# First image: TensorE's five tap sums spread over three intervals, GpSimd adding into the ninth product

## The edit

TensorE's sum of tap 4 moves into the next block, between that block's tile 2 and its second broadcast (for the last block: into the first block of the second image). The tile 0 of the next block now stands ahead of taps 0 and 1; tap 2 follows the third broadcast, and tap 3 the tile 1 of the next block. GpSimd adds taps 5, 6 and 7 into LAST as soon as all products of the block are there, and adds LAST to ScalarE's copy at the end. ScalarE's copy of the sum, the pieces of the next image, the sums of the finished block and the signs stand in another order. GpSimd no longer adds the last part of the magnitudes, nor the three taps of a part: TensorE takes six pieces of them for each half in `sum_weights` (12 products with a vector of ones instead of 2), which moves to the second image's first block.

```diff
--- before.py
+++ after.py
@@ -390,24 +390,21 @@
 
             def sum_block_early(g, acc):
 
-                pool.wait_ge(last_ready, g + 1)
-                for i, k in enumerate(POOL_TAPS):
+                pool.wait_ge(prod_done, (g + 1) * TAPS)
+                for i, k in enumerate(POOL_TAPS[:-1]):
                     if g + i > 0:
                         pool.wait_ge(added, g * SUMS + i)
-                    pool.wait_ge(prod_done, g * TAPS + PRODUCED[k])
-                    pool.tensor_tensor(acc, acc, PROD[:, k, :, :] if k < SUMS else LAST, ALU.add
-                                       ).then_inc(added, 1 if i + 1 < len(POOL_TAPS) else SUMS - i)
+                    pool.tensor_tensor(LAST, LAST, PROD[:, k, :, :], ALU.add).then_inc(added, 1)
+                pool.wait_ge(added, g * SUMS + len(POOL_TAPS) - 1)
+                pool.wait_ge(last_ready, g + 1)
+                pool.tensor_tensor(acc, acc, LAST, ALU.add).then_inc(added, SUMS - len(POOL_TAPS) + 1)
 
             def sum_abs(i):
 
-                adds = [(WRAW[:, sign_part(0)], WRAW[:, sign_part(i)])]
-                if i == SIGN_PARTS - 1:
-                    adds += [(WRAW[:, 0:KT * P], WRAW[:, k * KT * P:(k + 1) * KT * P]) for k in range(1, PART_TAPS)]
                 pool.wait_ge(abs_ready, i + 1)
-                for m, (total, term) in enumerate(adds):
-                    if i + m > 1:
-                        pool.wait_ge(abs_added, i + m - 1)
-                    pool.tensor_tensor(total, total, term, ALU.add).then_inc(abs_added, 1)
+                if i > 1:
+                    pool.wait_ge(abs_added, i - 1)
+                pool.tensor_tensor(WRAW[:, sign_part(0)], WRAW[:, sign_part(0)], WRAW[:, sign_part(i)], ALU.add).then_inc(abs_added, 1)
 
             def step(im):
                 if not im.here:
@@ -419,9 +416,9 @@
                     if isinstance(n, int) and (n, j) == (1, 0):
                         pool.wait_ge(abs_summed, 1)
                     if early(g):
-                        if 1 < j <= SIGN_PARTS and g < NB:
-                            sum_abs(j - 1)
                         sum_block_early(g, acc)
+                        for i in {4: (1, 2), 5: (3, 4)}.get(j, ()):
+                            sum_abs(i)
                         continue
                     if later(n - 1):
                         pool.wait_ge(stored[j], (n - 1) * 16)
@@ -583,20 +580,19 @@
                 g, buf = n * NB + b, (parity + b) % 2
                 hidden(g, buf)
                 high(j, 2, (im.parity + j) % 2)
+                if j > 0:
+                    early_sum(j - 1, im.parity, j - 1)
+                high(g, 0, buf)
                 normalise(*norm_block(im, j))
-                if j < 4:
-                    x_piece(im.n + 1, 1 - im.parity, 2 * j)
-                high(g, 0, buf)
-                if j < 4:
-                    x_piece(im.n + 1, 1 - im.parity, 2 * j + 1)
-                if j >= 1:
-                    x1_piece(im.n, im.parity, j - 1)
+                for piece in ((0, 1, 2), (3, 4), (5,), (6, 7), (), (), ())[j]:
+                    x_piece(im.n + 1, 1 - im.parity, piece)
                 if j == 4:
                     root(0, im.n + 1)
                 high(g, 1, (buf + 1) % 2)
-                if j < SIGN_PARTS:
-                    signs(j)
-                early_sum(j, im.parity, j)
+                if j >= 1:
+                    x1_piece(im.n, im.parity, j - 1)
+                for i in ((), (), (0,), (), (1, 2), (3, 4), (5,))[j]:
+                    signs(i)
 
             def step(im):
                 for j in range(NB):
@@ -610,6 +606,8 @@
                         hidden(g, buf)
                     if im.here:
                         high(im.n * NB + j, 2, (im.parity + j) % 2)
+                    if j == 0 and second:
+                        early_sum(EARLY - 1, 1 - im.parity, NB - 1)
                     if im.before and j >= 1:
                         split(im.n - 1, 1 - im.parity, j if j > 1 else 0, 0)
                     if j == 0 and im.before and not second:
@@ -856,7 +854,7 @@
                         products(g, parity, j, 0)
                     if j == 2 and im.before:
                         low_half(n - 1, 1, 1)
-                    if isinstance(n, int) and (n, j) == (1, 0):
+                    if isinstance(n, int) and (n, j) == (1, 1):
                         channel_scales()
                     if j == 1 and im.before:
                         scale_and_bias(1, n - 1, 1 - parity)
@@ -1028,9 +1026,13 @@
             def sum_weights():
 
                 pe.wait_ge(ones_ready, 1)
-                pe.wait_ge(abs_added, SIGN_PARTS - 1 + PART_TAPS - 1)
+                pe.wait_ge(abs_added, SIGN_PARTS - 2)
+                pe.wait_ge(abs_ready, SIGN_PARTS)
+                pieces = [sign_part(i).start + k * KT * P for i in (0, SIGN_PARTS - 1) for k in range(PART_TAPS)]
                 for o in range(KT):
-                    ins = pe.matmul(PS[:, UP, o:o + 1], WRAW[:, P * o:P * (o + 1)], ONES[:, :], start=True, stop=True)
+                    for begin in pieces:
+                        ins = pe.matmul(PS[:, UP, o:o + 1], WRAW[:, begin + P * o:begin + P * (o + 1)], ONES[:, :],
+                                        start=begin == pieces[0], stop=begin == pieces[-1])
                 ins.then_inc(abs_summed, 1)
 
             def group_average(kind, n):
@@ -1077,20 +1079,21 @@
                     pe.wait_ge(chain[0], STEPS + 3)
                 hidden(n, b)
                 weight_tile(g, 2, buf)
-                keep_clock(4)
+                if g > 0:
+                    add_products(g - 1, 4)
+                else:
+                    keep_clock(4)
                 broadcast(g, buf, 1)
-                add_products(g, 0, 1)
+                keep_clock(2)
                 weight_tile(next_g, 0, next_buf)
-                add_products(g, 2)
                 if j == 4:
                     pe.wait_ge(t_ready, g + 2)
                     group_average(0, im.n + 1)
-                keep_clock(3)
+                add_products(g, 0, 1)
                 broadcast(g, buf, 2)
+                add_products(g, 2)
                 weight_tile(next_g, 1, next_buf)
-                add_products(g, 3, 4)
-                if j == NB - 1:
-                    sum_weights()
+                add_products(g, 3)
 
             def step(im):
                 n, parity = im.n, im.parity
@@ -1115,6 +1118,9 @@
                         convolve(c[0], c[2], 0, 6)
                     if im.here:
                         weight_tile(g, 2, buf)
+                    first = isinstance(n, int) and (n, j) == (1, 0)
+                    if first:
+                        add_products(EARLY - 1, 4)
                     if c:
                         convolve(c[0], c[2], 6, 18)
 
@@ -1124,6 +1130,8 @@
                         convolve(c[0], c[2], 18, 26)
                     if nxt:
                         weight_tile(next_g, 0, next_buf)
+                    if first:
+                        sum_weights()
                     if j == 4 and im.after:
                         pe.wait_ge(t_ready, g + 2)
                         group_average(0, n + 1)
```

## The computation

```python
def _L0_conv_ref(x, w1, gamma, beta, mean, var, w2, b2):      # x: (16, 256, 56, 56)
    t = einsum('bchw,oc->bohw', x, w1)                         # 64 hidden units
    t = relu(t * scale + (beta - mean * scale))                # scale = gamma / sqrt(var + eps)
    weight = einsum('bchw,oc->bohw', t, w2) + b2               # 9 taps x 16 groups, for every pixel
    patches = the 9 shifts (3x3, padded) of x, by 16 groups of 16 channels
    return (weight * patches).sum(over the 9 taps)

def _L1_conv_ref(x, w):
    scale = mean(abs(w)) of each output channel
    return conv3x3(x, scale * sign(w))                         # 256 -> 256 channels, padding 1

x = x + _L0_conv_ref(_gn(x), ...)      # _gn: group normalisation, 32 groups
x = x + _L1_conv_ref(_gn(x), w)
```

## Baseline

| | before |
|---|---|
| median of 3 runs | 2034.52 us (2034.41 to 2034.62) |
| profiled execution, its own time | 2033.95 us |
| span of the profile | 2032.1 us |
| busy over the span | PE 97%, DVE 89%, POOL 82%, ACT 61% |
| 50 to 60 us, busy of 10 us | PE 8.96, DVE 9.31, ACT 9.90, POOL 4.77; granted clock 1.00 |
| 140 to 150 us, busy of 10 us | PE 3.93, DVE 8.65, ACT 8.15, POOL 9.74; granted clock 0.50 |
| 170 to 180 us, busy of 10 us | PE 10.00, DVE 9.22, ACT 8.34, POOL 9.69; granted clock 1.00 |

### One profiled run, no edit

The page is one execution under the profiler, slowest core; times in us unless marked ns, Lnnn a source line. Parts: engine busy times, 40 slices in busy tenths (PEclk is TensorE's granted clock), DMA queues, the critical chain, the costliest instruction groups (busy, mean ns, idle before and its releaser), DMA issues.

```text
span 2032.1 us, 33186 instructions
## 1 busy us (share of the span) xinstructions
PE 1974.3 (97%) x10862; PEld 966.0 (48%) x10862; DVE 1814.4 (89%) x2101; ACT 1241.7 (61%) x2120; POOL 1672.7 (82%) x795
## 2 busy tenths in 40 slices
PE   7969999999999999999999999999999999999999
PEld 4434444444444444444444444444444444444455
DVE  6888999898999989999898999989899998999866
ACT  6867575665757567575665757566575765745431
POOL 3689888888888888888888888888888888888861
PEclk9979999999999999999999999999999999999999
DMA  4100202002020200202011020200202011000001
GB/s 182 64 1 19 91 29 91 19 29 93 28 92 28 91 30 28 91 28 92 30 36 80 28 88 28 91 28 28 93 28 91 28 65 54 28 28 28 28 37 55
DMA packets 36162, 108.08 MB, mean 53 GB/s; under 512 B 2960, under 2 KB 30704, under 8 KB 31984
## 3 DMA queue, kind: packets, MB, share of 16 engines
q1 hardware_dynamic: 35952, 105.55, 13.5%
HBM read 54.16 MB, written 51.38 MB: 52 GB/s over the span
## 4 chain that ended last, share of the span: by engine, by line
PE 79%; DVE 9%; issue 7%; ACT 3%; POOL 0%; DMA 0%; SPq 0%; DVEq 0%; ACTq 0%; POOLq 0%
PE PS L1023 60%; PE PS L989 5%; PE PS L1004 4%; PE PS L978 4%; PE PS L1162 3%; PE PS L1048 3%; ACT JUNK_X L465 2%; DVE WZ L777 1%; DVE PROD L742 1%; DVE PROD L744 1%; DVE HL L785 1%; DVE T L770 1%; ACT PS L534 1%; DVE PROD L746 1%; DVE X L792 1%
## 5 line engine op out<-in xcount | busy, mean ns | idle before, releaser
L1023 PE MATMUL PS<-HL,CW 128*128 128x456 f16 (+1 forms) x7560 | 1546.9, 354 | 2.1 <-DVE HL L785 2.0
L436 POOL TENSOR_TENSOR X<-X,PROD 128x912 f32<-128x912 f32 x630 | 1337.5, 2123 | 87.5 <-POOL X L436 44.8
L1023 PEld LDWEIGHTS PS<-HL,CW 128*128 128x128 f16 x7560 | 708.8, 97 | 722.3 <-issue 75.1
L523 ACT ACTIVATE WH<-PS,B,MASK 96x456 f16<-96x456 f32 x336 | 243.6, 725 | 311.5 <-PE PS L989 309.7
L465 ACT ACTIVATE JUNK_X<-X 128x784 f16<-128x784 f32 (+1 forms) x464 | 411.1, 888 | 17.4 <-POOL X L436 10.5
L742 DVE TENSOR_TENSOR PROD<-PS,XN 128x2736 f32<-128x2736 f32 x112 | 336.6, 3005 | 56.0 <-PE PS L1004 46.5
L436 POOL TENSOR_TENSOR X<-PROD 128x912 f32<-128x912 f32 x105 | 223.4, 2128 | 159.2 <-DVE PROD L742 159.2
L749 DVE TENSOR_TENSOR PROD<-PS,XN 128x1824 f32<-128x1824 f32 x112 | 230.1, 2054 | 65.0 <-PE PS L1004 53.0
L512 ACT ACTIVATE T<-PS,BNF 64x228 f16<-64x228 f32 x224 | 120.3, 537 | 251.1 <-PE PS L978 247.9
L777 DVE SCALAR_TENSOR_TENSOR WZ<-PS,B,WH 96x456 f16<-96x456 f32 x336 | 228.2, 679 | 21.7 <-ACT WH L523 21.3
L744 DVE TENSOR_TENSOR PROD<-PS,XN 128x1824 f32<-128x1824 f32 x112 | 229.4, 2048 | 1.9 <-POOL X L436 1.9
(11 more groups left out here) (81 smaller groups left out, 999.9 us busy)
## 6 DMA issues: line engine op xcount, KB each, us to landing
out_dram<-X SPq DMA_DIRECT2D x111, 448.0 KB, 2.9
X<-x_dram SPq DMA_DIRECT2D x30, 1568.0 KB, 9.9
X<-x_dram SPq DMA_DIRECT2D x4, 784.0 KB, 6.7
X<-conv_w_dram SPq DMA_DIRECT2D x1, 2304.0 KB, 11.9
out_dram<-X SPq DMA_DIRECT2D x2, 224.0 KB, 1.9
X<-w2t_dram SPq DMA_DIRECT2D x1, 144.0 KB, 7.2
SEL<-sel_dram SPq DMA_DIRECT2D x1, 72.0 KB, 6.7
GAVG<-group_avg_dram SPq DMA_DIRECT2D x1, 64.0 KB, 8.1
```

The costliest lines, as they stand in the source:

```text
L436: pool.tensor_tensor(acc, PROD[:, 0, :, :] if i == 1 else acc, PROD[:, k, :, :], ALU.add).then_inc(added, 2 if i == 1 else 1)
L523: act.activation(WH[:, buf, :], PS[0:TPT * WROWS, WTILE, 0:WIDE], ACT.Identity, bias=B2[:, 2, i:i + 1], scale=MASK[:, :]).then_inc(high_re ...
L1023: ins = pe.matmul(PS[:, CONV + o, rows], CW[:, t, k, P * o:P * (o + 1)], HL[:, h, t, tap_of(b, k)][:, rows], start=first, stop=last)
```

## Forecast, written ahead of the run

It took TensorE to hold most of the first image's block loop. Block gain, ScalarE's delays with next-image pieces, and the weight passes summed as -7 + 6.3 + 2.5, about +2 us: 2036.5 us, range 2026.5 to 2044.

## Timing with the edit

Run time went up by 0.93%.

| | before | after |
|---|---|---|
| median | 2034.57 us (2034.41 to 2036.71) | 2053.18 us (2053.02 to 2054.45) |
| ratio, 95% interval | | 1.0093 (1.0081 to 1.0106) |
| profiled execution, its own time | 2033.95 us | 2053.24 us |
| span of the profile | 2032.1 us | 2051.3 us |

What follows compares the result with a forecast made beforehand.

Steps and rivals of the forecast that it cites:

- The gain of the sums: First image's blocks: tap 4 under the next block's first products makes a block 12.75 us instead of 13.76, 7 us over seven.
- The delay by the signs on ScalarE: First image: signs before the next hidden units make VectorE wait, 0.7 us (one part) or 2.2 (two); blocks 2, 4, 5, 6 lose 5.8.
- The main forecast: Whole kernel: gains and losses add to about +2 us, 2036.5 us, no change to speak of; chance of same 0.37.
- its case for slower: First image: ScalarE's delays halve TensorE's clock in blocks 5 and 6, sums 8 us more each, 2050 us; chance of slower 0.33.
- The sum of weights: Second image's first block: passes grow from 4 to 24, taking 4 us, of which 2 us more, or 3 to 4 at half clock.

## Looking back

### Why the prediction was wrong

**The step that failed: the sum had no term for anything behind the second image's first block, so the loop over the later images was taken to keep its time.** The forecast, 2036.5 us, added up the first image and the second image's first block, and came to about +2 us. In the two traces the change has cost 2.6 us when the third block of the second image is past, so that sum was near, in part by chance: 1.4 of the 2.6 us are gone when the loop is put back to its old place, and the sum left out the clock in the first image and over-sized one term, as told below. But the measured time was 2053.18 us, because the loop over images 2 to 13, two in each pass, whose instructions are the same, lost 16.6 us in five steps, one at each of its turns. The change takes 84 instructions out of TensorE's program ahead of this loop. With that, TensorE stopped for about 2 us at each of the five turns, in the middle of the passes for the hidden units, waiting for nothing that the profile shows ("1.99 <-issue", 10.0 us in all where before had 0.0), and behind four of them its granted clock was 0.50 for a few us.

**That the place of the loop in the program is the cause was shown both ways.** With 84 instructions of no other use put into the idle start of TensorE, and all of the change kept, the kernel took 2035.83 us, a ratio to before of 1.0005 (0.9995 to 1.0014). With the order of before kept and 84 instructions taken out (four short clock-keeping products made into one as long, in each of seven blocks), it took 2055.13 us, a ratio of 1.0088 (1.0071 to 1.0105), with the pause behind the same pass. The new order thus costs next to nothing in all, and moving the loop costs some 18 us (a ratio of 1.0093 against 1.0005) to 19 us (2055.13 against 2036.01 us).

**What the pause is made of is less certain.** The trace has a queue for instructions whose transfers are 16 KB each: 99 of them before and with the loop put back, 103 after and with the loop moved in the kernel before, so their number goes with the place of TensorE's loop. The Trainium skill, "Runtime: NRT & Kernel Launch", section Instruction fetch mechanics, says that the sequencer's memory is refilled in 16 KiB blocks of 256 instructions, and that a "taken branch whose target isn't in the current 2-page window forces a DMA fetch of the target page before execution can continue". The trace agrees with the 16 KB and with a wait at the turn. It adds that the wait of 2 us stands not at the loop's first instruction (0.42 us there, as before with 0.53) but behind seven passes, three of the selection and four of the hidden units.

One 16 KB transfer begins within 1 us behind each of the turns, with and without a pause: at the first turn of the kernel after it starts at 488.68 us and takes 1.1 us, in the kernel before it starts at 486.42 us and takes 1.0 us. In all ten turns with a pause, five after and five with the loop moved in the kernel before, TensorE goes on 1.2 to 1.4 us behind the end of this transfer. My reading is that the border of a block lies behind the seventh pass and TensorE waits for the block behind it, whereas with the loop 84 instructions later it has work enough until that block can be used. The runs show that the place decides, and the times fit the reading; they do not show the blocks' borders themselves.

**The gain of the sums was right in mechanism and size.** The forecast was about 12.75 us instead of 13.76 for a block, by moving tap 4 under the next block's first products. Where nothing else interfered, in blocks 1 and 2 of the first image (counted from 0), a block took 12.77 us.

**The delay by the signs on ScalarE was right in mechanism and near in size; the clock behind it was left out.** The forecast was that signs between the last tile and the next hidden units delay VectorE, by 0.7 us where ScalarE takes one part of the signs and 2.2 where it takes two, 5.8 us in all. The chain of waits goes through them at the start of blocks 3, 5 and 6 of the first image and of the second image. With the signs moved ahead of the last tile's high part (and the loop where it was before), the kernel took 2030.54 us, 5.3 us less than with the loop put back alone, and blocks 3 and 6 came down from 15.06 and 16.52 to 12.78 and 12.77 us. A part of those 2.3 and 3.75 us, however, was no delay by ScalarE but the clock: after the idle time in front of taps 0 and 1 it was at 0.50 in these two blocks, and those sums took 4.6 us instead of 3.1. Without these 1.5 us the delay was some 0.75 us behind one part and 2.2 behind two; in block 5, behind two parts, it was 1.25. The main forecast left the clock out, and its case for slower named it with the wrong price and one wrong block: 8 us each in blocks 5 and 6, where it was 1.5 each in blocks 3 and 6. That this case's 2050 us is close to the measured time is therefore chance.

**The sum of weights was over-sized.** The forecast was a loss of 2.5 us by 24 passes, some 4 us long, in the second image's first block. They took 3.38 us, and VectorE waited 0.88 us behind them where it had waited 0.21, so they cost some 0.7 us (with the loop put back they took 3.00 us and the wait was 0.50).

### What to carry to other kernels

A change ahead of a hardware loop also moves the loop in the program of every engine that gets more or fewer instructions by it. Where a trace shows loss in a stretch whose instructions have not changed, set the starts of the same instruction side by side, block by block, and see whether the loss comes in steps at the turns, with nothing between; an engine that waits there for "issue" alone points to its program, and padding it by the number of instructions taken out tests that. Judge a new order only with the loop's place held fixed: here the order alone was worth 1.0005 (0.9995 to 1.0014), and with its signs moved 0.9973 (0.9963 to 0.9984), while the first measurement said 1.0093 (1.0081 to 1.0106).

### What the runs showed of the hardware

- At a loop's turn TensorE waited at most 0.73 us for "issue" ahead of the loop's first product, at some turns less than 0.15 us. With the loop's start 84 instructions earlier in the program it waited 1.9 to 2.3 us more, seven passes behind the turn, at each of ten turns.
- At those ten turns it went on 1.2 to 1.4 us behind the end of a 16 KB transfer of instructions that had begun 0.35 to 0.95 us behind the turn and taken 1.0 to 1.5 us.
- In the kernel after the granted clock was 0.50 for a few us behind four of the five pauses of 2 us, which made a step 3.4 to 4.2 us instead of 2.05.
